# Retention and router of a hybrid layer: squares summed on ScalarE, and the closing iteration in another order

**Profile.** How to read it: one execution, slowest core, us unless ns; L and a number is a source line. 1 busy time by engine, 2 the same in 40 slices (tenths; PEclk the granted TensorE clock), 3 DMA queues, 4 the chain that set the end, 5 groups by cost and what they waited for, 6 DMA issues and landing times.

```text
span 799.6 us, 11019 instructions
## 1 busy us (share of the span) xinstructions
PE 631.2 (79%) x3188; PEld 402.7 (50%) x3188; DVE 477.5 (60%) x1467; ACT 280.7 (35%) x577; POOL 246.1 (31%) x190
## 2 busy tenths in 40 slices
PE   2779989989998777964699999999996868897600
PEld 1345846647587533431247666576665754343200
DVE  5353788888867443433654668867948883334306
ACT  1445164263425532320043354333442534223200
POOL 0103002003002467885122302302211126778720
PEclk9979999999999998798699999978998979659955
DMA  9991100100189669644790004100005744894469
GB/s 311 375 320 59 54 0 33 52 34 0 54 332 334 196 139 230 128 60 51 249 303 1 27 27 139 47 5 33 20 35 188 257 141 128 197 237 65 63 182 366
DMA packets 68364, 109.34 MB, mean 137 GB/s; under 512 B 7368, under 2 KB 46775, under 8 KB 67808
## 3 DMA queue, kind: packets, MB, share of 16 engines
q1 hardware_dynamic: 51392, 88.11, 32.9%
q0 software_dynamic: 11264, 12.31, 10.3%
q10 hardware_dynamic: 5664, 8.39, 2.9%
HBM read 77.35 MB, written 35.65 MB: 141 GB/s over the span
## 4 chain that ended last, share of the span: by engine, by line
PE 38%; DVE 22%; DMA 14%; issue 10%; DVEq 7%; POOL 3%; ACT 3%; ACTq 0%; POOLq 0%; SPq 0%
PE bank L824 10%; DMA acc<-arena,dst_ring 8%; PE bank L816 7%; PE bank L1004 7%; DMA arena<-zrows,src_ring 3%; PE bank L978 3%; PE bank L1117 2%; DMA arena<-acc 2%; DVE firsts L1287 2%; DVEq L1291 2%; POOL arena L487 2%; PE bank L1113 1%; PE bank L1090 1%; PE bank L994 1%; POOL acc L493 1%
## 5 line engine op out<-in xcount | busy, mean ns | idle before, releaser
L824 PE MATMUL bank<-wregion,arena 128*128 128x256 f32 x512 | 115.2, 384 | 2.7 <-DVE arena L1374 2.7
L816 PE MATMUL bank<-arena,wregion 128*128 128x512 f32 x224 | 103.2, 615 | 7.8 <-DVE arena L1193 4.5
L824 PEld LDWEIGHTS bank<-wregion,arena 128*128 128x128 f32 x512 | 97.6, 192 | 19.9 <-DVE arena L1374 3.5
L1473 DVE SCALAR_TENSOR_TENSOR arena<-arena,bank 64x96 f32<-64x96 f32 x128 | 40.1, 313 | 112.7 <-ACT arena L694 95.4
L493 POOL DMA_INDIRECT acc<-arena,dst_ring x64 | 94.9, 1482 | 33.9 <-issue 18.5
L1004 PE MATMUL bank<-wregion,arena 128*128 128x512 f32 x192 | 90.2, 616 | 5.4 <-ACT arena L774 2.8
L487 POOL DMA_INDIRECT arena<-zrows,src_ring x64 | 64.4, 1007 | 35.6 <-issue 21.9
L816 PEld LDWEIGHTS bank<-arena,wregion 128*128 128x128 f32 x224 | 43.1, 197 | 60.7 <-issue 48.8
L1004 PEld LDWEIGHTS bank<-wregion,arena 128*128 128x128 f32 x192 | 36.0, 196 | 47.6 <-issue 39.0
L967 PE MATMUL bank<-ident_s,arena 128*128 128x128 f32 x128 | 30.9, 328 | 35.6 <-DMA arena<-zrows,src_ring 33.2
L553 POOL TENSOR_TENSOR arena<-arena 128x512 f32<-128x512 f32 x16 | 21.1, 1321 | 117.7 <-ACT arena L773 117.7
(11 more groups left out here) (192 smaller groups left out, 1083.5 us busy)
## 6 DMA issues: line engine op xcount, KB each, us to landing
wgu_ring<-w_gu SPq DMA_DIRECT2D x38, 384.0 KB, 4.3
arena<-w_gu SPq DMA_DIRECT2D x26, 384.0 KB, 7.3
acc<-zero SPq DMA_DIRECT2D x4, 2304.0 KB, 16.7
arena<-acc SPq DMA_DIRECT2D x18, 512.0 KB, 6.9
wdn_ring<-w_down SPq DMA_DIRECT2D x38, 192.0 KB, 5.8
zrows<-zW SPq DMA_DIRECT2D x8, 640.0 KB, 3.6
arena<-w_down SPq DMA_DIRECT2D x26, 192.0 KB, 4.9
acc<-ybuf SPq DMA_DIRECT2D x8, 512.0 KB, 3.0
```

What stands on the lines that cost most here:

```text
L816: last = pe.matmul(bank[:, dst + m, :], w[:, kb, at + m * P:at + (m + 1) * P], src[:, kb, :], start=(kb == 0), stop=(kb == KB - 1))
L824: last = pe.matmul(bank[:, dst + s // 2, (s % 2) * D:(s % 2 + 1) * D], lhs(s, kb), w[:, kb, :], start=(kb == 0), stop=(kb == blocks_in - 1))
L1473: last = dve.scalar_tensor_tensor(out=h2[rows, j % 2, :], in0=sg2[rows, j % 2, :], scalar=w, in1=bank[rows, 2 + j % 2, F:2 * F], op0=ALU.m ...
```

**Timings so far.**

| what | before |
|---|---|
| median of the runs | 798.98 us |
| profiled execution, its own time | 801.58 us |
| its span | 799.6 us |
| TensorE matmul busy | 631.2 us (79%) |
| VectorE busy | 477.5 us (60%) |
| ScalarE busy | 280.7 us (35%) |
| GpSimd busy | 246.1 us (31%) |
| chain that ended last | TensorE 38%, VectorE 22%, DMA 14%, issue 10% |
| from 435 to 619 us: TensorE, VectorE, ScalarE busy | 167.1, 136.2, 71.8 of 184 us |

**Reference program.**

```python
# retention: 8 heads, q and k 32 wide, v 64 wide
scores = einsum('bihd,bjhd->bhij', q * scale, k) * D[None]      # D: causal decay
o = einsum('bhij,bjhd->bihd', scores, v)
rms = rsqrt(mean(o * o, axis=-1, keepdims=True) + EPS)          # per token and head
o = o * rms * g_norm_weight
o = o * (g * sigmoid(g))
y = o.reshape(B, T, H * DV) @ Wo

# router, over 64 experts in 8 groups of 8
scores = sigmoid(x @ gate_w); scores_b = scores + bias
group_scores = sum of the two highest scores_b of each group
keep the 4 best groups; of their experts the 6 best scores_b
w = scores of the chosen / their sum * 2.5
# each expert takes its first 48 tokens; h = silu(x w_gate) * (x w_up); y = h w_down, weighed and summed
y + (silu(x @ ws_gate) * (x @ ws_up)) @ ws_down                 # the shared expert
```

**Patch.** Seven things are done. ScalarE squares each head of a tile by itself (eight activations of 64 columns with a sum as second output) where it squared the tile at once, and VectorE's reductions fall away. In the closing iteration VectorE norms tiles 0 and 1 ahead of the choice of experts, and the product of the weights and the shift of the countdown go to GpSimd, for the first layer's last sequence too. TensorE's turn of the choice and the first rounds of the token list come one iteration later. TensorE waits for the square and the mask bank by tile and not ahead of them all. The reciprocal root takes one step for its first guess and not two. The candidates are formed in one instruction and not four, and the sum of the weights comes with their product. The minimum of the group scores comes behind the first carry. GpSimd's products of the shared expert no longer wait for the last choice.

```diff
@@ -135,7 +135,6 @@
         osb = take(SUB, HV)
-        osq = rot.rearrange("p a b c -> p (a b) c")
         ogT = qkT
@@ -482,6 +481,14 @@
 
+            def weigh(p):
+
+                pool.wait_ge(S["taken"], p)
+                pool.wait_ge(S["zw_stored"], p * 16)
+                pool.sem_inc(S["gated"], 1)
+                pool.tensor_tensor(zW[:, :, D:ROW], won[:], winv[:, :, None].to_broadcast([P, SUB, E]), ALU.mult)\
+                    .then_inc(S["zw_ready"], 1)
+
             def experts(layer):
@@ -514,8 +521,9 @@
                 pool.wait_ge(S["xg_zeroed"], layer + 1)
-                pool.wait_ge(S["taken"], SEQS * (layer + 1))
                 for b in range(SEQS):
+                    if b == SEQS - 1:
+                        weigh(SEQS * (layer + 1))
                     pool.wait_ge(S["sh_up_ready"], SEQS * layer + b + 1)
@@ -554,6 +562,9 @@
                     gated(s)
+                if not nxt:
+                    weigh(b + SEQS)
+                    pool.tensor_scalar(countdown_s[:], countdown_s[:], float(-T), None, ALU.add).then_inc(S["shifted"], 1)
 
@@ -771,7 +782,10 @@
                         act.activation(osb[:, s], bank[:, 4 + s % 2, :], ACT.Copy).then_inc(S["osb_ready"], 1)
-                        act.activation(osq[:, s], bank[:, 4 + s % 2, :], ACT.Square).then_inc(S["sq_ready"], 1)
+                        for h in range(HEADS):
+                            last = act.activation(qkT[:, s, h // 2, h % 2 * DV:(h % 2 + 1) * DV], bank[:, 4 + s % 2, h * DV:(h + 1) * DV],
+                                                  ACT.Square, accum_out=sums[:, s * HEADS + h:s * HEADS + h + 1])
+                        last.then_inc(S["sq_ready"], 1)
 
@@ -863,6 +877,8 @@
                 pe.wait_ge(S["sh_hT_ready"], SEQS * layer + b + 1)
+                if b == 1:
+                    pe.wait_ge(S["taken"], SEQS * (layer + 1))
                 if b >= 2:
@@ -1011,13 +1027,13 @@
                             turn_halves(y2_next, 0, "y2n_ready", "tw_done", b * 2, halves)
-                        if prev:
-                            pe.wait_ge(S["sq_ready"], b * SUB)
                         for half in halves:
...
                                 if prev and s == 1:
-                                    pe.wait_ge(S["og_ready"], b * (SUB + 1) - 1)
+                                    pe.wait_ge(S["taken"], b + (SEQS - 1))
+                                if prev and s == 2:
+                                    pe.wait_ge(S["sq_ready"], b * SUB)
                                 project(b, s, 2 + s, wqk_s, "qk_done")
@@ -1028,20 +1044,19 @@
                     pe.wait_ge(S["state_ready"], b * (SUB - 1))
-                    if now:
-                        pe.wait_ge(S["og_ready"], b * (SUB + 1))
-                    else:
-                        pe.wait_ge(S["og_ready"], b * (SUB + 1) - 2)
+                    pe.wait_ge(S["og_ready"], b)
                     for s in range(SUB):
                         if not now and s == 2:
-                            pe.wait_ge(S["og_ready"], b * (SUB + 1) + 1)
+                            rows_out(1)
+                            prep_chosen(b + (SEQS - 1), 1)
+                            pe.wait_ge(S["og_ready"], b + 1)
                         if s >= 2:
...
                         last.then_inc(S["tog_done"], 1)
-                        if not now and s:
+                        if not now and s % 2:
                             rows_out(s - 1)
@@ -1121,7 +1136,7 @@
                             state_add(s)
-                    if prev:
+                    if prev and nxt:
                         prep_chosen(b + SEQS, 1)
@@ -1144,9 +1159,7 @@
                 u, r, t = var[:, 0:n], rstd[:, 0:n], newton[:, 0:n]
-                dve.tensor_scalar(r.bitcast(I32), u.bitcast(I32), 1, None, ALU.logical_shift_right)
-                after()
-                dve.tensor_scalar(r.bitcast(I32), r.bitcast(I32), -1.0, float(0x5f3759df), ALU.mult, ALU.add)
+                dve.tensor_scalar(r.bitcast(I32), u.bitcast(I32), -0.5, float(0x5f3759df), ALU.mult, ALU.add)
                 after()
@@ -1201,10 +1214,11 @@
                 dve.tensor_tensor(hi1[:], g8[:, :, 0:4], g8[:, :, 4:8], ALU.max)
+
+            def group_sums():
+
+                g8 = scb[:].rearrange("p s (g e) -> p (s g) e", e=GE)
                 dve.tensor_tensor(lo1[:], g8[:, :, 0:4], g8[:, :, 4:8], ALU.min)
-
-            def group_sums():
-
                 for hi, lo, hi_n, lo_n, w in ((hi1, lo1, hi2, lo2, 2), (hi2, lo2, hi3, lo3, 1)):
@@ -1233,11 +1247,10 @@
                 after()
-                for s in range(SUB):
-                    dve.tensor_tensor(
-                        cand[:, s, 0:E].rearrange("p (g e) -> p g e", e=GE),
-                        scb[:, s, :].rearrange("p (g e) -> p g e", e=GE),
-                        shut[:, s * GROUPS:(s + 1) * GROUPS, :].to_broadcast([P, GROUPS, GE]), ALU.subtract)
+                dve.tensor_tensor(cand[:, :, 0:E].rearrange("p s (g e) -> p s g e", e=GE),
+                                  scb[:].rearrange("p s (g e) -> p s g e", e=GE),
+                                  shut[:].rearrange("p (s g) o -> p s g o", g=GROUPS).to_broadcast([P, SUB, GROUPS, GE]),
+                                  ALU.subtract)
                 after()
@@ -1253,18 +1266,23 @@
 
+            def take_scores():
+
+                for s in range(SUB):
+                    dve.scalar_tensor_tensor(out=won[:, s], in0=sc[:, s], scalar=1.0, in1=chosen[:, s],
+                                             op0=ALU.mult, op1=ALU.mult, accum_out=wsum[:, s:s + 1])
+                after()
+                dve.reciprocal(winv[:], wsum[:])
+                after()
+                dve.tensor_scalar(winv[:], winv[:], ROUTE_SCALE, None, ALU.mult)
+
             def weigh(p):
 
-                dve.tensor_tensor(won[:], sc[:], chosen[:], ALU.mult)
-                after()
-                dve.tensor_reduce(wsum[:], won[:], AX.X, ALU.add)
-                after()
-                dve.reciprocal(winv[:], wsum[:])
+                take_scores()
                 after()
...
                 dve.sem_inc(S["gated"], 1)
-                dve.scalar_tensor_tensor(out=zW[:, :, D:ROW], in0=won[:], scalar=ROUTE_SCALE,
-                                         in1=winv[:, :, None].to_broadcast([P, SUB, E]), op0=ALU.mult, op1=ALU.mult)\
+                dve.tensor_tensor(zW[:, :, D:ROW], won[:], winv[:, :, None].to_broadcast([P, SUB, E]), ALU.mult)\
                    .then_inc(S["zw_ready"], 1)
@@ -1280,7 +1298,7 @@
 
-                if first == 0 and keep:
+                if first == 0 and last == ROUNDS and keep:
                     dve.tensor_scalar(countdown_s[:], countdown_s[:], float(-T), None, ALU.add)
@@ -1314,18 +1332,15 @@
 
-            def prep_route(p):
+            def prep_last(p, phase):
+
                 dve.wait_ge(S["sc_ready"], p)
...
                 choose()
-                weigh(p)
-
-            def prep_last(p, phase):
-
-                prep_route(p)
+                take_scores()
                 take_choices(p, phase)
@@ -1572,7 +1587,8 @@
                         if not now and half == 0:
-                            first_tokens(1, 2)
+                            take_choices(b + (SEQS - 1), 1)
+                            first_tokens(0, 2)
                     prep_scale(b)
@@ -1593,11 +1609,17 @@
 
-                    def squares(s):
-                        dve.wait_ge(S["sq_ready"], b * SUB + (s + 1))
-                        dve.tensor_reduce(sums[:, s * HEADS:(s + 1) * HEADS],
-                                          osq[:, s].rearrange("p (h d) -> p h d", d=DV), AX.X, ALU.add)\
+                    def norm_heads(lo, hi):
+                        n = (hi - lo) * HEADS
+                        dve.wait_ge(S["sq_ready"], b * SUB + hi)
+                        dve.tensor_scalar(var[:, 0:n], sums[:, lo * HEADS:hi * HEADS], 1.0 / DV, EPS, ALU.mult, ALU.add)
+                        after()
+                        rsqrt(n)
+                        dve.wait_ge(S["og1_ready"], b * SUB + hi)
+                        heads = osb[:, lo:hi].rearrange("p s (h d) -> p (s h) d", d=DV)
+                        dve.tensor_tensor(heads, heads, rstd[:, 0:n, None].to_broadcast([P, n, DV]), ALU.mult)\
                            .then_inc(S["og_ready"], 1)
+                        after()
 
@@ -1607,39 +1629,27 @@
                     carry(1)
-                    squares(0)
                     mask(3)
...
                     carry(2)
-                    if prev:
+                    if nxt:
+                        if prev:
+                            choose()
+                            weigh(b + SEQS)
+                            take_choices(b + SEQS, 1)
+                        norm_heads(0, SUB)
+                        if prev:
+                            first_tokens()
+                    else:
+                        norm_heads(0, 2)
```

(36 more changed lines are left out.)

**Estimate beforehand.** A chain between VectorE and TensorE was taken to set the time where the change acts. The sum 3.5 + 1.5 + 5.5 + 1 - 1.5 = 10 us off 799 gave 789 us, range 783 to 798.

**Outcome.** Faster: a run takes 2.8% less time than it did.

The changed kernel took 779.66 us (median of 4 runs, 776.94 to 780.75), the kernel before 799.78 us beside it (4 runs). The ratio is 0.9723, with a 95% interval of 0.968 to 0.9765: 20 us faster, twice the 10 us that were forecast, and outside the range of 783 to 798.

What follows compares the result with a forecast made beforehand.

Steps and rivals of the forecast that it cites:

- the two loop iterations: The two middle retention iterations: with the roots and half of the reductions kept as gain, 3.5 us together.
- What bounds the stretch: Retention iterations: a chain between VectorE and TensorE sets the time; in the expert loops, unchanged gathers and scatters set the end.
- The late sums eat most of the gain: First three retention iterations: eight activations take 2.1 us or more against 0.6, last sums about 2 us later, eating most gain.
- The first iteration, forecast at 0: First retention iteration: the later sums from ScalarE eat the gain, put at 0.
- The minimum ahead of the carry: Three retention iterations: the minimum, 1.35 us beside GpSimd's product, moves behind the carry and frees about 1 us in each.
- The closing iteration: Closing retention iteration: 1.5 us at its start; norming two tiles ahead of the choice gives 5.5 us to the last router.
- GpSimd's shared products beside the route: Last route steps: GpSimd's shared products now run beside them and cost 1 to 2 us over two layers.
- The first layer: Mixer: roots and candidates give about 1 us.
- The way to the slower side: Every tile: activations with a sum at twice 0.27 us make TensorE wait, 805 us; slower by over 1% at 0.06.

**Why the forecast was right in its direction and wrong in its size.**

The change made the kernel faster by 20 us (779.66 us against 799.78). The main cause is that VectorE's instructions between TensorE's stages grew shorter and fewer. The two traces without a fall of the clock in the loop show 15.8 us outside the expert stages (503.2 and 487.4 us). Built up step by step, 8.1 us of these come with the short steps alone (one step fewer in each root, one instruction for the candidates, the weights summed with their product, the minimum behind the carry; 789.8 us measured). Another 5.5 come with the sums on ScalarE and TensorE's waits by tile (785.5 us), though 1.0 of them lies in the first layer, which that step leaves as it was. The closing iteration's order and GpSimd's part bring the last 2.2 (779.7 us).

The forecast of 10 us had two terms far too small. It gave the first layer about 1 us, which brought 2.7 to 3.8. And it let ScalarE's late sums eat most of the gain of the reductions, so that the two loop iterations stood at 3.5 us and brought 5.4, and the first iteration at 0 and brought 1.1.

- **What bounds the stretch.** The forecast saw a chain that passes between VectorE and TensorE, with TensorE idle ahead of the turned tiles. Right in the first layer, in the loop and in the closing iteration, where cuts on VectorE moved the marks behind them, and the expert stages showed no gain of their own. In the first iteration the short steps moved nothing (54.6 us with and without them): there TensorE waited 1.26 us for ScalarE's last square, and its own projections then set the pace.
- **The late sums eat most of the gain: one of the two steps that failed.** The forecast took four small activations of 1.06 us as the measure, so 2.1 us or more for eight, had the last sums come about 2 us later than the square, and set that against the gain on VectorE. Eight squares with their sums, started 0.195 us apart, held ScalarE 1.74 us from start to end, where the square took 0.59, so the sums come 1.15 us later. And the delay doesn't count in full, as VectorE was the later of the two. In the loop's second iteration of the kernel before, its last reduction ended at 554.59, 2.5 us behind the square (551.51 and 0.59 us):

```profile
551.01 0.60 ACT L773 ACTIVATE arena<-bank 128x512 f32<-128x512 f32 x1 [2.12 <-PE bank L1117]
...
551.51 0.59 ACT L774 ACTIVATE arena<-bank 128x512 f32<-128x512 f32 x1
...
553.90 0.69 DVE L1598 TENSOR_REDUCE sums<-arena 128x8 f32<-128x512 f32 x1
...
554.68 0.18 DVE L1629 TENSOR_SCALAR var<-sums 128x32 f32<-128x32 f32 x1
```

  In the changed kernel the copy of the last tile and the root's first input are

```profile
536.30 0.60 ACT L784 ACTIVATE arena<-bank 128x512 f32<-128x512 f32 x1 [1.36 <-PE bank L1132]
...
538.56 0.18 DVE L1615 TENSOR_SCALAR var<-sums 128x32 f32<-128x32 f32 x1 [0.66 <-ACT arena L786]
```

  2.26 us apart, and 3.67 before (551.01 and 554.68). VectorE now waits 0.66 us for ScalarE, and the two loop iterations still gain 1.6 and 1.4 us by the sums. With the sums put back on VectorE alone the kernel took 786.8 us, 7 us more, and its stages without experts 6.1 us more.
- **The first iteration, forecast at 0.** It gained 1.1 us. TensorE's first two projections no longer wait for the last square: with that, the short steps and the sums still on VectorE it takes 53.1 us, 1.5 less, where the short steps alone leave it at 54.6. The later sums take 0.4 back. The forecast had read the late sums, but gave the freed wait no price.
- **The minimum ahead of the carry.** Forecast at 1 us in three iterations. It is 1.28 us, shown by the distance of two masks (5.00 to 3.72), but in two iterations: in the loop's second the minimum doesn't meet GpSimd's product, and that distance is 3.5 us in both kernels (5.5 in the trace with the fall of the clock). The two loop iterations together gained 5.4 us (58.6 to 55.0, 54.5 to 52.7), forecast at 3.5.
- **The closing iteration.** Forecast: 1.5 us at its start and 5.5 from the order. The last row sum came 5.7 us earlier after the iteration's first mask (6.3 in the second trace), not 7. The first turn came 6.6 us earlier and was not what ends the iteration. TensorE then went through 5.41 us of row sums and turned the choice at 598.02, so the turn of the last two tiles began at 598.46, 1 us after their norm had ended (596.26 and 1.23 us). The 5.41 us are in part the clock: it was granted at 0.50 from 594 to 596 us, and in the second trace, where the stretch from the first mask to the last row sum has a mean of 1.00, the same row sums took 3.72 us and the turn began with the end of the norm. From the kernel with the short steps and the sums but the old order to the changed one, the last row sum moves by 3.1 us (3.7 in the second trace); the rest is the short steps (2.1) and the sums (0.4). The reason given for 5.5 us was thus right in place and too large. The order and the sums pay together: from the kernel with the short steps alone (66.5 us for this stretch), the new order without the sums gives 66.9, the sums in the old order 66.0, and both 64.0.
- **GpSimd's shared products beside the route.** Forecast at 1 to 2 us over both layers. In the second layer it is 1.0 to 1.3 us: from the last row sum to the last list the changed kernel takes 31.4 and 31.7 us, the one with the old order and without this part 30.4. The rows below, from the changed kernel's last route, show two of the three products holding an instruction of VectorE. In the first layer nothing was lost: in its last route the products meet neither instruction, and the maximum and the group sum take their 0.29 and 0.19 us.

```profile
615.75 1.00 POOL L529 TENSOR_TENSOR sh_halves<-sh_halves 128x384 f32<-128x384 f32 x1 [8.88 <-ACT sh_halves L607]
615.94 0.96 DVE L1216 TENSOR_TENSOR hi<-scb 128x128 f32<-128x128 f32 x1
...
616.82 0.28 DVE L1221 TENSOR_TENSOR lo<-scb 128x128 f32<-128x128 f32 x1
...
618.53 1.04 POOL L529 TENSOR_TENSOR sh_halves<-sh_halves 128x384 f32<-128x384 f32 x1 [1.78 <-ACT sh_halves L607]
618.78 0.83 DVE L1230 TENSOR_TENSOR gsum<-hi,lo 128x32 f32<-128x32 f32 x1
...
622.32 0.99 POOL L529 TENSOR_TENSOR sh_halves<-sh_halves 128x384 f32<-128x384 f32 x1 [2.76 <-ACT sh_halves L607]
...
622.73 0.21 DVE L1264 MATCH_REPLACE8 cleft<-ctop,cand 128x66 f32<-128x66 f32 x1
```

  The maximum took 0.96 us at 615.94 where it takes 0.29 undisturbed, and the group sum 0.83 at 618.78 where it takes 0.19. The replacement at 622.73, with the third product beside it, took its usual 0.21. The Trainium skill, in "GPSIMD Engine Reference", section Specifications, says that GpSimd shares its SBUF interfaces with VectorE and that they contend when VectorE's instruction has two SBUF inputs. The rows agree: both that were held have two, and a mask with one source in PSUM ran 1.22 us beside such a product.
- **The first layer: the other step that failed.** Forecast: about 1 us from roots and candidates. It was 2.7 to 3.8 us (265.6 and 266.1 to 262.2 and 263.0), the largest term missed. The roots alone brought 1.3 against the second trace of before, all short steps 2.8: the mixer's iterations hold the same route and roots, and the forecast read no row of VectorE's share of the chain there. Where in the mixer's iterations the gain arises is not shown.
- **The remainder.** Medians differ by 20.1 us, the stages without experts by 15.8. One of two traces of the kernel before ran 5.9 us longer in one loop iteration, at a mean clock of 0.60, and none of the seven other traces shows a fall there. The two expert stages together took 288.9 and 291.0 us before, 290.9 and 294.1 after, so they hold no gain. The whole executions of these traces say less than the medians: 794.1 us for the kernel before without the fall, 780.2 and 783.8 for the changed one. And 794.1 lies below all seventeen timed runs of the kernel before (795.7 to 806.4), 783.8 above all four of the changed one (776.9 to 780.8). Whether the shorter chain makes such a fall rarer is open: eight traces with one fall among them don't tell.
- **The way to the slower side.** The forecast saw 805 us if each activation with a sum cost twice 0.27 us, as TensorE would wait for the bank. It cost 0.22 us (1.74 for eight), and no matmul of the changed kernel waited for these activations.

Of the 10 us that were missed, 5.8 are wrong sizes: with the charge for GpSimd, 1.5 us, split over both layers, the first layer gave 3.9 us for 0.25, the first iteration 1.1 for 0, the loop 5.4 for 3.5, and the closing stretch 5.4 for 6.25. The other 4.3 lie between the executions timed and the two traces compared, and their cause is open.

**What to carry to other kernels.**

Where two engines hand a chain to and fro, small cuts of 0.2 to 1.3 us on the one that holds the other add up, in every iteration and layer that calls the same helper, wherever that engine is the one waited for (8.1 us here, and nothing in the first iteration, where TensorE waited for ScalarE): count the calls on the chain before you price a helper's step. A heavier instruction stream on the engine with time to spare costs only what it overruns the other's own path, so price it by the later of the two paths. And take two traces of the kernel before: here one of them carried a fall of the clock that cost 5.9 us and was missing in the other, so it can't be booked on the change.

**What the runs showed of the hardware that was not expected.**

- An activation of 128x64 with its accumulator read out is two instructions in the trace, of 245 and 232 ns mean. The pairs overlap and start 0.195 us apart. Eight take 1.74 us from start to end, 0.22 apiece, where four plain activations of the same width, a sigmoid from SBUF, took 1.06 us, 0.27 apiece.
- VectorE's counterpart, a product with a sum over 64 columns, takes 223 ns and 84 ns for the read-out, and starts every 0.15 us.
- An instruction of VectorE with two SBUF inputs that meets a product on GpSimd ended 0.04 to 0.15 us behind that product: it took 1.35 us for 0.29, 0.96 for 0.29, 0.83 for 0.19. The Trainium skill, in "SBUF — State Buffer", section Terms, says that the port pair is locked for the whole instruction and the loser blocks; the rows agree.
- TensorE's granted clock fell to 0.50 while it waited 5.67 us for VectorE, and the turn behind it took 1.94 us for 1.06. In the changed kernel the wait for that turn is 0.83 us, the turn ran at full clock, and the 0.50 came 3 us later in one trace of two (5.41 us of row sums for 3.72).
